# A graph network layer on TensorE: summing the neighbours of four tiles at a time, with eight message buffers for four

## The edit

`add_up` is called for four tiles in a row behind tiles 3, 7, 11 and 15, and no longer for two behind every odd tile. The messages have eight buffers in place of four, and the credit with which VectorE may run ahead of the sums grows with them. GpSimd rewrites a quarter of the adjacency weights at steps 6, 9, 13 and 15, in place of 6, 8, 12 and 15, since it waits for the sums of that quarter.

```diff
+MSG_TILES = 8
+SUM_TILES = 4
...
-QUARTER_STEPS = [6, 8, 12, 15]
+QUARTER_STEPS = [6, 9, 13, 15]
...
-        msg = sb("msg", [P, 4, 2, HALF])
+        msg = sb("msg", [P, MSG_TILES, 2, HALF])
...
-        FILT_CREDIT, MSG_CREDIT, Y_CREDIT, OUT_CREDIT = 2, 8, 1, 32
+        FILT_CREDIT, MSG_CREDIT, Y_CREDIT, OUT_CREDIT = 2, 2 * MSG_TILES, 1, 32
...
             def messages(t, b, n):
-                buf = n % 4
+                buf = n % MSG_TILES
...
             def add_up(t, n):
...
-                                                msg[:, n % 4, u, c * F:(c + 1) * F],
+                                                msg[:, n % MSG_TILES, u, c * F:(c + 1) * F],
...
                     filter1(t + 2, buf)
                     if n == 1:
                         start_sum(b)
-                    if n % 2 == 1:
-
-                        add_up(t - 1, n - 1)
-                        add_up(t, n)
+                    if n % SUM_TILES == SUM_TILES - 1:
+
+                        for k in range(SUM_TILES - 1, -1, -1):
+                            add_up(t - k, n - k)
```

## The computation

```python
# x, adj: (64, 128, 128); W1 (128, 64), all other weights (128, 128)
h = jnp.maximum(_layernorm(x, axis=-1), 0.0)
x = x + _L0_gnn_ref(h, adj, adj, W1, b1, W2, b2, Wa, Wd1, bd1, Wd2, bd2)

def _L0_gnn_ref(r, e, A, W1, b1, W2, b2, Wa, Wd1, bd1, Wd2, bd2):
    def ssp(x):
        return jax.nn.softplus(x) - LN2
    offsets = jnp.linspace(0.0, CUTOFF, NG)      # 64 of them
    width = offsets[1] - offsets[0]
    coeff = -0.5 / (width * width)
    diff = e[:, :, :, None] - offsets
    g = jnp.exp(coeff * diff * diff)
    h = ssp(jnp.einsum('bijg,fg->bijf', g, W1) + b1)
    Wf = jnp.einsum('bijf,gf->bijg', h, W2) + b2
    rf = jnp.einsum('bjd,fd->bjf', r, Wa)
    Am = A[:, :, :, None]
    Wf = Wf * Am
    y = jnp.einsum('bjf,bijf->bif', rf, Wf * Am)
    y = ssp(jnp.einsum('bif,df->bid', y, Wd1) + bd1)
    y = jnp.einsum('bid,ed->bie', y, Wd2) + bd2
    return y
```

## The kernel as it stood

| | before |
|---|---|
| time, median of 3 (us) | 3498.27 |
| lowest and highest (us) | 3497.09, 3498.33 |
| span of the profiled execution (us) | 3495.5 |
| PE busy | 3472.2 (99%) |
| PEld busy | 3050.4 (87%) |
| DVE busy | 3090.5 (88%) |
| ACT busy | 3178.2 (91%) |
| POOL busy | 1539.8 (44%) |
| mean granted TensorE clock | 0.999 |
| chain that ended last, by engine | PE 99% |
| chain, by line | L601 53%, L589 27%, L621 15% |

### Its profile

The page is one execution under the profiler, slowest core; times in us unless marked ns, Lnnn a source line. Parts: engine busy times, 40 slices in busy tenths (PEclk is TensorE's granted clock), DMA queues, the critical chain, the costliest instruction groups (busy, mean ns, idle before and its releaser), DMA issues.

```text
span 3495.5 us, 105411 instructions
## 1 busy us (share of the span) xinstructions
PE 3472.2 (99%) x37522; PEld 3050.4 (87%) x37522; DVE 3090.5 (88%) x5920; ACT 3178.2 (91%) x3209; POOL 1539.8 (44%) x1487
## 2 busy tenths in 40 slices
PE   8999999999999999999999999999999999999999
PEld 6888888888888888888888888888888888888887
DVE  7888888888888888888888888888888888888888
ACT  8999999999999999999999999999999999999998
POOL 4444444444444444444444444444444444444443
PEclk9999999999999999999999999999999999999999
DMA  5333333343333333333333333333333333333331
GB/s 132 76 75 89 87 76 76 78 91 82 75 81 83 87 76 75 89 85 77 76 77 91 83 75 79 83 89 76 75 89 84 79 76 76 89 86 75 77 84 42
DMA packets 69372, 283.99 MB, mean 81 GB/s; under 512 B 11376, under 2 KB 36208, under 8 KB 36336
## 3 DMA queue, kind: packets, MB, share of 16 engines
q1 hardware_dynamic: 69360, 283.85, 35.8%
HBM read 279.61 MB, written 4.19 MB: 81 GB/s over the span
## 4 chain that ended last, share of the span: by engine, by line
PE 99%; DVE 0%; DMA 0%; issue 0%; SPq 0%; POOL 0%; DVEq 0%; ACT 0%
PE filt_ps L601 53%; PE z_ps L589 27%; PE y_ps L621 15%; PE slot_ps L642 1%; PE slot_ps L631 1%; PE slot_ps L638 1%; PE y_ps L612 1%; PE slot_ps L628 0%; PE slot_ps L635 0%; DMA weights_sb<-weights 0%; DVE parts L400 0%; POOL parts L270 0%; DVE xn L327 0%; SPq L205 0%; DVE parts L406 0%
## 5 line engine op out<-in xcount | busy, mean ns | idle before, releaser
L270 POOL TENSOR_TENSOR parts<-gauss,parts 64x512 fp32r<-64x512 f32 x1027 | 1330.3, 1295 | 1724.3 <-DVE parts L400 1724.3
L601 PEld LDWEIGHTS filt_ps<-weights_sb,h 128*128 128x128 f32 x16384 | 1954.9, 192 | 85.6 <-issue 40.7
L601 PE MATMUL filt_ps<-weights_sb,h 128*128 128x128 f32 x16384 | 2014.4, 276 | 1.4 <-DVE rf L336 0.7
L518 ACT ACTIVATE soft<-z_ps,weights_sb 128x1024 f32<-128x1024 f32 x1025 | 1140.2, 1112 | 285.0 <-PE z_ps L589 268.8
L420 DVE TENSOR_TENSOR msg<-filt_ps,rf 128x512 f32<-128x512 f32 x2048 | 1342.8, 687 | 47.8 <-PE filt_ps L601 12.8
L555 ACT ACTIVATE h<-soft 128x1024 f32<-128x1024 f32 x1024 | 1077.5, 1052 | 12.2
L400 DVE CAST parts<-gauss 64x512 fp32r<-64x512 f32 x2054 | 864.0, 421 | 66.5 <-issue 18.1
L406 DVE TENSOR_TENSOR parts<-gauss,parts 64x512 fp32r<-64x512 f32 x1027 | 709.3, 691 | 32.1
L589 PE MATMUL z_ps<-parts,w_high 128*128 128x512 f32 x2052 | 731.1, 437 | 2.9 <-DVE parts L406 2.1
L589 PE MATMUL z_ps<-parts,w_low 128*128 128x512 f32 x2052 | 643.4, 395 | 0.0
L506 ACT ACTIVATE sq<-dist_wide,weights_sb 128x1024 f32<-128x1024 f32 x515 | 587.7, 1141 | 8.5 <-DMA weights_sb<-weights 8.0
(11 more groups left out here) (50 smaller groups left out, 513.3 us busy)
## 6 DMA issues: line engine op xcount, KB each, us to landing
dist_wide<-distances SPq DMA_DIRECT2D x516, 512.0 KB, 6.2
x_sb<-x_t SPq DMA_DIRECT2D x65, 64.0 KB, 1.8
adj_sb<-adj_t SPq DMA_DIRECT2D x65, 64.0 KB, 1.8
out_t<-out_sb SPq DMA_DIRECT2D x64, 64.0 KB, 1.6
weights_sb<-weights SPq DMA_DIRECT2D x1, 545.5 KB, 6.8
```

The lines of the kernel that those rows point to most:

```text
L270: nc.gpsimd.tensor_tensor(parts[0:M, buf, 1, :], gauss[M:2 * M, n % 4, :], parts[M:2 * M, buf, 1, :].bitcast(fp32), ALU.subtract).then_inc ...
L518: nc.scalar.activation(soft[:, buf, :], z_ps[:, buf, :], ACT.Exp, bias=b1_col[:, 0:1]).then_inc(exp_done, 1)
L601: last = nc.tensor.matmul(filt_ps[:, u, c * F:(c + 1) * F], h[:, buf, k:k + N], w2_sb[:, :], start=True, stop=True)
```

## Forecast, written ahead of the run

TensorE was taken to bound the kernel, its chain of waits 99% PE. The sum was 3498 + 83 (stalls) - 24 (turns) = 3557 us; predicted slightly under it, 3552 us, range 3515 to 3590.

## Timing with the edit

Run time went up by 1.7%.

| | before | after |
|---|---|---|
| time, median of four (us) | 3498.12 | 3558.47 |
| lowest and highest (us) | 3497.09, 3498.33 | 3558.33, 3558.93 |
| span of the profiled execution (us) | 3495.5 | 3556.7 |
| PE busy | 3472.2 (99%) | 3465.6 (97%) |
| ACT busy, and idle for z (L518, now L520) | 3178.2 (91%), 268.8 | 3174.7 (89%), 344.4 |

The three times of before shown above have a fourth beside them here. The change makes the kernel slower by a ratio of 1.0173, 95% interval 1.0159 to 1.0188: 60 us. The granted TensorE clock is 0.999 in both. The lines of `kernel.py` have moved by 2: `filter2` is L603, `filter1` L591, `add_up` L623, Ln L557, messages L422.

The account below looks back on a forecast made before the run.

Parts of the forecast that it names:

- Odd tiles stall because the Gaussian stands between their Exp and Ln: At tile 7 softplus and hand-overs need 3.30 us, the gap without sums is 2.72 us: PE stalls about 0.6 us.
- Small matmuls shorten the other stalls: Small matmul groups cut the stalls at tiles 11 and 15 to about 0.4 and 0.3 us; opening sum covers tile 3.
- the forecast loss of 83 us: TensorE's stalls at odd tiles left without sums before their filter: about 1.3 us per batch, 83 us in 64.
- The turns save 24 us: Turns to sums removed behind tiles 1, 5, 9 and 13 save about 0.37 us per batch, 24 us in 64.
- VectorE keeps up: By the prediction's count, VectorE keeps pace in the changed kernel; no size was given.
- The strongest way to the other side: Even tiles' slack spreads over the group, no stall appears, only turns count: 3474 us; faster by over 0.2%, chance 0.11.

Follow-up runs that it names:

- the runs without waits: Gaussians cut to an eighth of their columns and messages to half, on the changed kernel: 3430.62 us; on the kernel before: 3497.53 us.

## Review

### Why the direction and the total were right, and two of the terms were not

**The main cause.** With the sums of four tiles in one go, TensorE waits at its filter for ScalarE's softplus at tiles 3, 7, 11 and 15 of each batch: 0.17, 0.62, 0.51 and 0.40 us, with 0.09 us of restart each (so much longer takes the tile behind the wait), 2.06 us per batch by the timeline, or 132 us, and 128 us by the runs. Fewer turns to the sums give back 67 us of them. With the Gaussian instructions cut to an eighth of their columns and the messages to half, so that TensorE's matmuls no longer wait for ScalarE or VectorE, the changed kernel took 3430.6 us; whole it takes 3558.5 us, and the kernel before, 3498.1 us. With only the sums moved back behind every odd tile it took 3497.9 us.

**Odd tiles stall because the Gaussian stands between their Exp and Ln: right.** z of such a tile is complete one tile's work ahead of its filter, which is 2.72 us; Exp, Gaussian and Ln take 3.01 us from start to end and the hand-overs some 0.3 more. In the kernel before, the 1.0 us of sums stood in that gap for every odd tile. Now the sums of four tiles stand in the gap of tiles 5, 9, 13 and 1, and those of 7, 11, 15 and 3 are left without. An even tile has no Gaussian there and fits. At tile 7 the wait was forecast as 0.6 us and measured as 0.62. A cut of the Gaussians alone took 90 us away (3468.0 us), though ScalarE was busy for only 89% of the span and idle for z 344 us: it was late at one place per four tiles, not short of time. No run moved a whole Gaussian out of the gap; the cut shows what its time there costs.

From the end of Ln to the start of the filter it is 0.13 us at all four tiles. The Trainium skill, "Perfetto Trace Analysis", section "DVE / Act Engine Instruction", has the end that a profile reports ahead of the time at which the semaphore's update is visible to the other engines. The trace agrees in that the filter starts 0.13 us behind that end; how much of it is the semaphore's, no run here shows.

The cut Gaussian took 0.30 us in place of 1.05, so 0.84 ns for each of the 896 columns left out. The Trainium skill, "ScalarE: Activation LUTs", section "Rules for kernel authors", gives about 0.3 us per instruction whose bias is a pointer operand and about 0.83 ns per element. The slope agrees; for 1024 columns this is an estimate of 1.15 us, where the Exp of z, which has such a bias, took 1.11 us and the Gaussian, which has none, 1.05: the measured times decide.

**Small matmuls shorten the other stalls: right in kind, taken too large.** The prediction gave tiles 3, 11 and 15 waits of 0, 0.4 and 0.3 us; they were 0.17, 0.51 and 0.40. It priced the small matmuls by what they took behind the sums (0.33 us for two instructions). Behind `filter1` in their new place the same two take 0.22 us (1556.58 to 1556.80) and a single one 0.11 us, so they cover less. The opening sum ahead of tile 2 took 0.43 us and now takes 0.34 (1515.18 to 1515.52). With these the four waits close: 0.62 us at tile 7, 0.62 - 0.11 at tile 11, 0.62 - 0.22 at tile 15 and 0.62 - 0.34 - 0.11 at tile 3. The smaller cover and the restart behind each wait, which was not in the sum, turn the forecast loss of 83 us into 128 us measured.

**The turns save 24 us: mis-sized, 67 us.** The prediction counted the two gaps around a run of sums (0.09 and 0.10 us) and not that a run of sums has a fixed part inside: two tiles' sums take 1.00 us, four tiles' take 1.87 us and not 2.00, so 0.13 us go with each of the four runs saved, 0.52 us per batch. The small matmuls and the opening sum, cheaper by 0.05 to 0.11 us each between `filter1` and a filter, are another 0.3 us per batch. With the counted 0.37 that is 1.2 us, or 77 us, and the runs without waits give 67. Some 6 us of the difference are the late message at tile 7, which costs 0.09 us per batch in that run too, and 2 us lie ahead of its loop, where TensorE waits 14.2 us in place of 11.9.

**The sum came out at 3557 us and the chip at 3558.5 by luck, because these errors nearly cancel:** the loss was short by 45 us and the gain by 43. The forecast went to 3552 us, "slightly under" the sum, with no row to say why, and came out 6 us too low. The total alone would have passed for a confirmation of both terms; only the runs without waits showed the two apart.

**VectorE keeps up: right for the time, but close, and no count was given for it.** With the messages cut to half the kernel took 3559.0 us, no better. Yet at tile 7, where VectorE also has the statistics of the next batch, the message that the filter needs ended only 0.02 us ahead of Ln. With the Gaussians cut, this one wait stayed, at 3.25 - 2.72 = 0.53 us or 34 us in 64 batches, and that is nearly all of why the kernel took 3468.0 us with one cut and 3430.6 us with both.

**The profile's name for the waits was the trap.** The chain puts 16% on VectorE and 2% on ScalarE, and of the waits at the filter 129 of the matmuls' 193, and all 257 of the weight loads' that name another engine, are given to the messages. The filter waits for h and for a message; at tiles 3, 11 and 15 the message named was done, or was not the one that this half of the filter needs. The constant 0.13 us behind Ln gave it away in the trace, and halving the messages (no change) and cutting the Gaussians (90 us less) settled it.

The strongest way to the other side was a time of 3474 us with no stall. The stalls did appear. Its price was too high by the missing terms of the turns: with the matmuls' waits taken away the kernel takes 3430.6 us.

### What to carry to other kernels

Before two pieces of work of the bounding engine are moved apart or together, ask what each hides: here the sums filled the gap in which ScalarE does Exp, Gaussian and Ln of an odd tile. A mean (ScalarE 91% busy, TensorE 99%) says nothing of it; take the latency of the longest step between two buffers' uses and set it against the shortest gap that the new order leaves. And where a wait has two semaphores, compare the constant between each candidate's end and the waiter's start before the profile's name is believed.

### What the runs showed of the hardware

- A run of sums on TensorE costs 0.13 us beyond its matmuls' pace (1.00 us for 32, 1.87 us for 64), besides the 0.09 us ahead of it and the 0.10 us behind it. The 0.13 us is the difference of two lengths, since no third was run. The profile has the weight loads idle by 0.36 us ahead of a run in either kernel, most often as "issue"; why, no run here shows.
- A small matmul costs by its neighbours: two instructions took 0.33 us between sums and a filter and 0.22 us between `filter1` and a filter.
- A filter takes 2.05 us and not 1.95 where its first weight load starts together with its first matmul and not 0.11 to 0.13 us ahead of it: directly behind sums (1016.83 for both), behind a wait (1546.04 and 1546.05), and in the run with both cuts where the loads alone were late (1531.47 and 1531.48, with no idle time of the matmuls).
- After a wait of 0.2 to 0.5 us the granted clock stayed at 1.00 in the batch (55.08 us with 1.06 us of PE idle), and the first tile behind the wait took 0.09 us longer.
